# Gathered tokens turned by way of DRAM and VectorE's squares of 32, in place of TensorE's identity products, in 20 of 32 units

**Profile.** One profiled execution on the slowest core, in us unless ns is written; L12 is line 12 of the kernel. 1 busy time (PEld: TensorE's weight loads), 2 busy tenths in 40 slices (PEclk: granted clock), 3 DMA queues, 4 the chain that ended last, 5 costly groups with the idle time before them and its releaser, 6 DMA issues.

```text
span 1065.6 us, 18745 instructions
## 1 busy us (share of the span) xinstructions
PE 1037.2 (97%) x6942; PEld 920.0 (86%) x6942; DVE 727.4 (68%) x1680; ACT 790.8 (74%) x1238; POOL 459.5 (43%) x422
## 2 busy tenths in 40 slices
PE   7989999999998999999999999999999999999998
PEld 6778888888877888889999999999999999998897
DVE  5688999898977888975445664555555454547646
ACT  4668888888687777787777776777776677777773
POOL 2124423322344444355544445554445554444474
PEclk8999999999999999999999999999999999999999
DMA  8066867533348544556333424545235343266863
GB/s 262 1 139 182 218 175 161 131 69 80 78 121 115 152 124 120 127 140 147 56 52 80 120 41 92 144 95 148 43 81 143 62 115 72 51 200 195 280 177 122
DMA packets 96891, 130.85 MB, mean 123 GB/s; under 512 B 17312, under 2 KB 82464, under 8 KB 95776
## 3 DMA queue, kind: packets, MB, share of 16 engines
q1 hardware_dynamic: 62960, 84.11, 25.3%
q0 software_dynamic: 33024, 44.75, 23.8%
q10 hardware_dynamic: 816, 0.79, 0.2%
HBM read 78.96 MB, written 42.27 MB: 114 GB/s over the span
## 4 chain that ended last, share of the span: by engine, by line
PE 81%; DVE 8%; ACT 6%; issue 4%; DMA 1%; SPq 0%; POOL 0%; DVEq 0%; ACTq 0%; POOLq 0%
PE psum L1970 32%; PE psum L1940 29%; PE psum L1758 8%; PE psum L1866 4%; PE psum L1914 2%; PE psum L1777 2%; PE psum L1888 1%; DVE st L1244 1%; PE psum L431 1%; DVE w_raw L1500 1%; DVE hs L1308 1%; DVE hit L217 1%; DMA ga_col<-in_L_attn_b_ga 1%; DVE x L1320 1%; ACT tx L1081 1%
## 5 line engine op out<-in xcount | busy, mean ns | idle before, releaser
L1970 PE MATMUL psum<-xT,w 128*128 128x512 f32 x1536 | 365.3, 395 | 1.9 <-DVE xT L1537 1.3
L1940 PE MATMUL psum<-w,hidT 128*128 128x256 f32 x3072 | 359.6, 278 | 1.3 <-DVE hidT L1550 1.3
L1940 PEld LDWEIGHTS psum<-w,hidT 128*128 128x128 f32 x3072 | 356.2, 188 | 3.7 <-DVE hidT L1550 1.7
L963 POOL DMA_INDIRECT ffn_rows<-rows_y,idx_cur x120 | 214.5, 1787 | 305.3 <-issue 246.6
L1970 PEld LDWEIGHTS psum<-xT,w 128*128 128x128 f32 x1536 | 284.3, 188 | 63.0 <-DVE xT L1537 1.7
L1550 DVE TENSOR_TENSOR hidT<-hf,hidT 128x512 fp32r<-128x512 f32 x256 | 176.0, 691 | 189.4 <-ACT hidT L1221 189.2
L1217 ACT ACTIVATE hf<-psum 128x512 f32<-128x512 f32 x256 | 152.6, 596 | 75.7 <-PE psum L1970 55.1
L453 POOL DMA_INDIRECT rows_in<-x_rows,idx_cur x128 | 131.6, 1028 | 85.8 <-DVE idx_cur L424 50.1
L1221 ACT ACTIVATE hidT<-hf 128x512 fp32r<-128x512 f32 x256 | 161.8, 632 | 8.1
L1119 ACT ACTIVATE rows_y<-psum,g_cur 128x256 f32<-128x256 f32 x124 | 51.8, 469 | 86.0 <-PE psum L1940 86.0
L413 DVE TENSOR_TENSOR place<-row_id,slot_u 128x1024 bf16<-128x1024 bf16 x64 | 76.3, 1222 | 1.1
(11 more groups left out here) (209 smaller groups left out, 1227.6 us busy)
## 6 DMA issues: line engine op xcount, KB each, us to landing
w_raw<-in_L_ffn_w SPq DMA_DIRECT2D x30, 1024.0 KB, 6.3
x_rows<-x SPq DMA_DIRECT2D x16, 516.0 KB, 3.9
x_buf<-in_L_attn_x SPq DMA_DIRECT2D x16, 512.0 KB, 6.0
ffn_rows<-scratch SPq DMA_DIRECT2D x8, 1024.0 KB, 8.5
x_buf<-bias_bc POOLq DMA_DIRECT2D x16, 512.0 KB, 7.8
scratch<-x_rows SPq DMA_DIRECT2D x12, 512.0 KB, 8.1
out_x<-scratch SPq DMA_DIRECT2D x12, 512.0 KB, 7.6
w_raw<-ffn_rows SPq DMA_DIRECT2D x12, 512.0 KB, 6.3
```

What stands on the lines that cost most here:

```text
L963: pool.indirect_dma_start(acc_dram[b], bass.IndirectOffsetOnAxis(ap=idx_cur[u % 4][:, t:t + 1], axis=0), rows_y[u % 2][:, t, :], None, com ...
L1940: ins = pe.matmul(y_tile(u, t), hidT[qs][:, k, t * P:(t + 1) * P], w2_s[n % 2][qm][:, k, :], start=(x_ == 0), stop=(x_ == len(terms) - 1))
L1970: ins = pe.matmul(h_bank(u, m), w1_s[n % 2][qs][:, k, m * P:(m + 1) * P], xT[qm][:, k, :], start=(x_ == 0), stop=(x_ == len(terms) - 1))
```

**Timings so far.**

| what | value |
|---|---|
| time, median of 3 runs (lowest to highest) | 1067.63 us (1067.07 to 1068.67) |
| the profiled execution's own time; its span | 1067.38 us; 1065.6 us |
| granted TensorE clock over the span | 0.996 |
| TensorE busy, 600 to 800 us and 800 to 950 us | 200.00 and 150.00 us |
| VectorE and ScalarE busy, 600 to 800 us | 108.02 and 152.09 us |
| DMA share in the same stretch | 0.42 |
| layer 1 and layer 2 products, busy | 365.3 and 359.6 us |
| `xT[1]` on VectorE (128x1024), one | 1225 ns |
| `place` on VectorE (128x1024), one, two for each unit | 1222 ns |

**Reference program.**

```python
h = _layernorm(x) * (1 + ca) + sa
x = x + ga * recurrence(h)                 # (4, 2048, 256): the first half of the kernel
h = _layernorm(x) * (1 + cb) + sb          # cb, sb: (4, 256), one value a channel and batch
# expert choice: each of 8 experts takes its 512 best tokens of each batch
probs = softmax(h @ gate_w); g, m = top_k(transpose(probs), 512)
xin = h[m]                                 # gathered tokens
y = g * (gelu(xin @ w1) @ w2)              # 256 -> 1024 -> 256
out = x + gb * bfloat16(scatter_add(y, m))
```

**Change tried.** In units 9 to 28 the normalised rows are stored to DRAM (512 KB), and after that store has landed four loads bring them back, each of them one quarter of the channels (64 of them, 256 bytes of each row) onto 32 partitions, with tokens b, b+32, ... on partition b. VectorE then transposes squares of 32x32 straight into `xf`, after it has finished the hidden tiles of the unit before. SyncE issues the five transfers, in its one queue among the weight loads. Channel order becomes "pairs" (channel = 2p + k), so all units turn strided columns, the modulation is reordered by eight small copies, and the first layer's weights are loaded with contiguous rows on each partition. One of six result buffers makes room for the quarters.

```diff
+    turn_dram = [nc.dram_tensor(f"normalised_rows{n}", (GT, D), F32, kind="Internal").ap() for n in range(2)]
-        w1_v = w1.rearrange("e (k p) h -> e p k h", p=P)
+        w1_v = w1.rearrange("e (p k) h -> e p k h", k=KD)
+        CROSSED = range(EARLY + 1, NU - 3)
-        res_own = [sbf(f"res_t{n}", [P, TT, D])[:] for n in range(2)]
+        res_own = [sbf("res_t0", [P, TT, D])[:]]
+        rows_q = sbf("rows_q", [P, CT, NQ, D // NQ])
@@ SyncE
+                def modulation_by_pairs():
+                    sp.wait_ge(s_kept, 4)
+                    for cols, pairs in ((cb1, cb1_q), (sbc, sbc_q)):
+                        for h in range(KD):
+                            for k in range(KD):
+                                sp.dma_start(pairs[h * P // KD:(h + 1) * P // KD, :, k], cols[k:P:KD, :, h],
+                                             allow_slow_non_contiguous=True).then_inc(f_mod, 16)
+                def exchange_until(u):
+                    while crossed and crossed[0] - 1 <= u:
+                        v = crossed.pop(0)
+                        sp.wait_ge(f_n, v + 1)
+                        sp.wait_ge(f_T, v)
+                        sp.dma_start(turn_dram[v % 2].rearrange("(c p) d -> p c d", p=P),
+                                     rows_in[v % 2][:, :, 0:D]).then_inc(f_xs, 16)
+                        sp.wait_ge(f_xs, 16 * (v - CROSSED[0] + 1))
+                        for i in range(NQ):
+                            sp.dma_start(rows_q[i * SQ:(i + 1) * SQ].rearrange("p c g d -> p (c g) d"),
+                                         turn_dram[v % 2][:, i * D // NQ:(i + 1) * D // NQ].rearrange("(t b) d -> b t d", b=SQ))\
+                                .then_inc(f_ex, 16)
                 for n in range(1, NL):
                     if n >= 2:
+                        exchange_until(SPLIT_IN[n - 1][1] - 1)
                         sp.wait_ge(f_ws, 4 * (n - 1) + 2)
                         sp.dma_start(w1_raw[:], w1_v[LOADS[n]]).then_inc(f_w1, 16)
+                    exchange_until(SPLIT_IN[n - 1][3] - 1)
                     sp.wait_ge(f_ws, 4 * (n - 1) + 4)
                     sp.dma_start(w2_raw[:], w2_v[LOADS[n]]).then_inc(f_w2, 16)
...
+                exchange_until(SPLIT_IN[NL - 1][3] - 1)
                 sp.wait_ge(f_ws, 4 * NL)
                 for k in range(GB, GB + AHEAD_R):
                     load_x1(k)
+                exchange_until(NU)
@@ ScalarE, turned_rows
+                    if u == 0:
+                        act.wait_ge(f_mod, 16 * 2 * KD * KD)
-                        ins = act.activation(xf[:, k, :], turned_in(u)[:, k, :], ACT.Identity, bias=sbc[:, b, k:k + 1],
-                                             scale=cb1[:, b, k:k + 1])
+                        from_ = xf if u in CROSSED else turned_in(u)
+                        ins = act.activation(xf[:, k, :], from_[:, k, :], ACT.Identity, bias=sbc_q[:, b, k:k + 1],
+                                             scale=cb1_q[:, b, k:k + 1])
@@ VectorE
+                def turn_squares(u):
+                    dve.wait_ge(f_ex, 16 * NQ * (u - CROSSED[0] + 1))
+                    dve.wait_ge(f_x, u)
+                    dve.transpose(xf[:].rearrange("p k (t b) -> p t k b", b=SQ),
+                                  rows_q[:].rearrange("p c g (a k) -> p (c g) k a", k=KD)).then_inc(f_T, 1)
                         if u == NU - 1 and m % 2 == 1:
                             direct(u - 1, m // 2)
+                    if u + 1 in CROSSED:
+                        turn_squares(u + 1)
@@ TensorE
-                            ins = pe.transpose(turned_in(u)[:, k, t * P:(t + 1) * P], rows_in[u % 2][:, t, k * P:(k + 1) * P],
+                            ins = pe.transpose(turned_in(u)[:, k, t * P:(t + 1) * P], rows_in[u % 2][:, t, k:D:KD],
                                                ident[:])
-                    if EARLY <= u < NU - 1:
+                    if EARLY <= u < NU - 1 and u + 1 not in CROSSED:
                         turn(u + 1)
```

More of the change, by code:

```diff
@@ L86, in sem @@
             return keep.enter_context(nc.semaphore(name))
-        held = [sem(f"waited_{n}") for n in ("pool", "act", "dve", "sp", "pe")]
+        held = [sem("waited_pool")]
         psum = [keep.enter_context(nc.psum_tensor(f"psum{n}", [P, 2, 512], F32)) for n in range(4)]
@@ L104, in adaln_kernel @@
         w2_raw = w_raw[:, KD * H:2 * KD * H].rearrange("p (k d) -> p k d", k=KH)
-        w1_v = w1.rearrange("e (k p) h -> e p k h", p=P)
+        SQ = 32
+        NQ = P // SQ
+        w1_v = w1.rearrange("e (p k) h -> e p k h", k=KD)
         w2_v = w2.rearrange("e (k p) d -> e p k d", p=P)
@@ L369, in adaln_kernel @@
         rows_in = [sbk("rows_in0", [P, CT, RW])]
-        sbk("apart_rows", [P, 24])
+        cb1_q = sbk("cb1_q", [P, B, KD])
+        sbc_q = sbk("sbc_q", [P, B, KD])
+        sbk("apart_rows", [P, 8])
         rows_in.append(sbk("rows_in1", [P, CT, RW]))
@@ L384, in adaln_kernel @@
         f_T = sem("rows_turned")
+        f_xs = sem("normalised_rows_stored")
+        f_ex = sem("row_quarters_loaded")
+        f_mod = sem("modulation_by_pairs")
         f_add = [sem(f"rows_added{b}") for b in range(B)]
@@ L762, in load_mod @@
                                  wmod[:, first * D:(first + parts) * D].rearrange("(k p) n -> p k n", p=P)).then_inc(s_wm[n], 16)
+                def modulation_by_pairs():
[5 more added lines that the diff above has]
+                                             allow_slow_non_contiguous=True).then_inc(f_mod, 16)
+                crossed = list(CROSSED)
+                def exchange_until(u):
[10 more added lines that the diff above has]
+                                .then_inc(f_ex, 16)
                 for k in range(KD):
@@ L793, in _ @@
                         sp.dma_start(w2_raw[:], w2_v[0]).then_inc(f_first, 16)
+                    if s == 4:
+                        modulation_by_pairs()
                     if 3 <= s < 3 + ZEROS:
```

**Predicted.** It took TensorE as having no idle time, about 23.2 us a unit, with most exchanges arriving late through SyncE's one queue. Its terms, 1067.6 - 8 + 30 + 54, gave 1144 us; it predicted 1140, range 1090 to 1180.

**Effect.** Slower: a run takes 6.3% more time than it did.

The changed kernel took 1135.86 us (median of four runs, 1132.13 to 1140.39) beside 1067.35 us before: ratio 1.0634, 95% interval 1.0615 to 1.0653, 68.5 us slower. The profiled execution took 1140.39 us, its span is 1138.6 us, and the granted TensorE clock over it 0.960 where it was 0.996.

A forecast was written before the change was run, and what follows sets the result against it.

The forecast's parts named there:

- The transposes are gained, 1.03 us in each of 20 units, if the exchange arrives in time: On TensorE: eight transposes leave each of 20 units, 20.6 us in all, if what replaces them arrives in time.
- Every exchange hides, and it ends at 1049: SyncE's queue: 256-byte packets go much faster, beside the weight load; ends at 1049 us; faster by over 0.2% had chance 0.11.
- Eight exchanges without a load ahead just fit and give 8 us: Units 10, 11, 14, 17, 20, 23, 26, 27: exchange takes 13 to 14 of 16 us, gaining about 8 us.
- Six units with a weight load alone ahead lose 30 us: SyncE's queue, 1,024 KB load ahead: load 6.3 us, store some 3 more, quarters 8.7; unit at 28, 5 us lost each.
- the four quarter loads: Loads after the store in SyncE's queue: 2,048 packets at 68 ns a packet on 16 engines, 8.7 us.
- Six units with up to 2.5 MB ahead lose 54 us: SyncE's queue, further transfers ahead: the last of such a batch landed 12.5 us after issue; 9 us put, 54 us.
- VectorE's later place and sums cost a few more: On VectorE: later place and sums cost a few us more, with no exact figure given.
- the forecast's three terms: The sum by units: 8 us gained in eight units, 30 us lost in six, 54 us lost in six others.

**Why the prediction was right, and where its terms missed.**

The main cause of the measured outcome is the place of the exchange in SyncE's one queue. An exchange is what the change put in the place of TensorE's transposes of one unit: a store to DRAM, four loads that wait for it (the quarters), and a transpose on VectorE (the squares). In eleven of the 20 stages the store stood behind a weight load of 1 MB, in five of these behind result transfers too, up to 2.5 MB in all, and in a twelfth, unit 28, behind 2 MB of result loads. In eleven of these twelve it needed 8.0 to 14.3 us to land, where a free one needs 3 to 4. (In unit 25 SyncE waited 8 us for a result store ahead of it before it issued the exchange.) The tokens arrived too late: VectorE waited 58.6 us for them in these twelve stages, and TensorE 57.8 us for `place`, the comparisons of the slot list, which VectorE makes after them. Shown by one edit: with the same transfers issued ahead of the weight loads the kernel took 1081.6 us in place of 1135.9, which is 54.2 of the 68.5 us lost. With the order kept and an eighth or a quarter of the bytes in most of the transfers ahead it took 1091.0 us, so it is the bytes ahead that count. Whether they hold the store up by their place in the queue or by filling the DMA engines no run shows.

The forecast was 1140 us (its own sum gave 1144) against 1135.86 measured. Point by point, from the profiled executions before and after (73.0 us apart), with the start of layer 1 of each unit as the mark (23.27 us a unit before):

- "The transposes are gained, 1.03 us in each of 20 units, if the exchange arrives in time" held in its direction, with a smaller amount. With the exchange issued first and VectorE's slot list ahead of the result sums, TensorE had no wait from 502 to 950 us, a unit took 22.4 us, and the kernel 1055.1 us. So a turn was worth 0.86 us, 17 us in 20 units and not 20.6. The 1.03 us overlap the products around them: the turn began at 593.60, and the slot list behind it only 0.87 us later, as this line of the kernel before shows:

```profile
594.47 0.55 PE L431 MATMUL psum<-vals_u,place 128*128 128x8 bf16 x16
```

- "Every exchange hides, and it ends at 1049", the forecast's strongest way to the other side, was not far off as what the exchange can bring (1067.6 less 20.6 is 1047.0), but it needs another order, not faster packets. In the run of 1055.1 us units 28 and 29 still took 5.6 us more than before the change.
- "Eight exchanges without a load ahead just fit and give 8 us" missed in its amount and sign. They arrived in time, but these eight units together took 5.9 us more than before. Five of them begin with the slow layer 1 of a unit whose exchange came late (13, 16, 19, 22, 25), at a granted clock of 0.79 to 0.88, which alone cost 10.6 us.
- "Six units with a weight load alone ahead lose 30 us" missed: they lost 10.1 us. The term that was mis-sized is the four quarter loads, put at 8.7 us from the queue's mean of 68 ns a packet. Measured, VectorE could start 4.6 to 6.0 us after their first issue in these units, 5.4 in the mean, and six times the difference is the 20 us. A mean over packets of 1.3 KB is no price for packets of 256 bytes.
- "Six units with up to 2.5 MB ahead lose 54 us" came out at 55.9 us. The forecast put 9 us a unit without working it out, so no term of it can be judged; one of the six, unit 28, had no weight load ahead but 2 MB of result loads.
- The sum left out TensorE's clock. Layer 1 was busy 20.7 us more over the kernel, at the lower clock after each wait of about 2 us or more.
- "VectorE's later place and sums cost a few more" held for the changed kernel as it stands: with the slot list ahead of the sums on VectorE, and the queue as it was, it took 1127.7 us, 8.2 less. It is too small for the kernel with the exchange issued first, where the same edit brought 26.5 us (1081.6 to 1055.1).
- The new channel layout, which the forecast did not price, cost 1.8 us when it alone was made (1070.05 beside 1068.28 us), in the very units that TensorE no longer turns in the changed kernel.

So direction and cause held. The size held by errors that cancel, which is luck: the sums by unit add up to 71.8 us where the forecast's three terms gave 76, but the first is 14 us above what was put and the second 20 us below. The 20.7 us of slower layer 1 divide as the profiles of the other runs show: it was busy 386.0 us in the changed kernel, 376.4 with the exchange issued first, 381.9 with VectorE's order alone changed, 367.6 with both and 365.3 before.

**What to carry to other kernels.**

Before a short transfer that another engine waits for is put into a queue, list what that queue issues ahead of it in every stage, with the bytes. Here a store landed in 3 to 4 us alone, 8 to 11 us behind 1 MB and 13 to 14 us behind 2.5 MB, and issuing it ahead of weight loads whose data was first read some 64 us later was worth 54 us. When work moves off the busiest engine, follow the engine that takes it over to the next thing that the busiest one needs from it: about 2 us more ahead of `place` on VectorE turned sums that had fitted into waits. And count a wait on TensorE with the slower products after it: here those after a wait of 2 us cost as much as those after one of 9 us.

**What the runs showed of the hardware.**

- Four loads of 128 KB in pieces of 256 bytes landed in 3.3 us each in the median. Where VectorE waited for them, in twelve stages, it could start 4.2 to 6.0 us after the first issue, sooner than the 8.7 us that the queue's mean packet time gives.
- In the stage of unit 15 the 16 DMA engines were busy at a share of 1.00 (242 GB/s) while the store landed behind a weight load of 1 MB, in 9.9 us.
- VectorE's transpose of 32x32 squares, 128x1024 fp32 with a stride of two elements at its input, took 1243 ns, against 1225 ns for a subtraction of the same size. The Trainium skill, "Vector Engine (DVE) Microarchitecture Reference", section "The reshape front-end and per-opcode configuration", says that the transpose is pipelined to sustain one element per cycle per lane; the trace agrees as far as it goes, since the transpose took only 18 ns longer than the subtraction.
- TensorE's operand load with every second fp32 column took 207 ns (141 ns dense), and yet cost the kernel under 2 us over 256 of them.
- A wait of TensorE of 7.5 to 8.9 us for `place` was followed by a layer 1 at a granted clock of 0.82 to 0.88 and 1.3 to 2.4 us longer (four units). Waits of 2.0 to 3.8 us in all, in six units, did as much: 0.79 to 0.89, and 1.3 to 2.7 us longer. Waits of 0.5 us, in two units, left it at 1.00.
